# Keys and values of two attention layers made at the start and kept in DRAM; rows of one ffn brought by transfers

**Trace summary.** How to read it: one execution, slowest core, us unless ns; L and a number is a source line. 1 busy time by engine, 2 the same in 40 slices (tenths; PEclk the granted TensorE clock), 3 DMA queues, 4 the chain that set the end, 5 groups by cost and what they waited for, 6 DMA issues and landing times.

```text
span 1145.1 us, 32331 instructions
## 1 busy us (share of the span) xinstructions
PE 1069.4 (93%) x11142; PEld 816.2 (71%) x11172; DVE 872.3 (76%) x2899; ACT 697.8 (61%) x1773; POOL 480.7 (42%) x582
## 2 busy tenths in 40 slices
PE   3579999999999999999999989999898999999999
PEld 2466666666666666665577768887787888878887
DVE  2558888888888888754688889897789999944553
ACT  2247777777777777765344468787555666654443
POOL 2545555556555555512344443332335454411110
PEclk9999999999999999999999999999999999999999
DMA  5112000000000000000000000000000000000000
GB/s 195 38 56 100 2 2 2 2 2 2 2 2 2 2 1 2 2 1 1 1 1 1 1 2 3 3 3 2 2 2 2 3 3 2 3 7 20 16 20 20
DMA packets 19680, 15.22 MB, mean 13 GB/s; under 512 B 9793, under 2 KB 17986, under 8 KB 19138
## 3 DMA queue, kind: packets, MB, share of 16 engines
q1 hardware_dynamic: 19522, 13.17, 3.7%
HBM read 11.03 MB, written 2.10 MB: 11 GB/s over the span
## 4 chain that ended last, share of the span: by engine, by line
PE 70%; DVE 10%; POOL 10%; issue 4%; ACT 3%; DMA 1%; SPq 1%; another core or an unknown queue 0%; DVEq 0%; ACTq 0%; POOLq 0%
PE banks L760 10%; PE banks L1428 6%; PE banks L1442 5%; POOL E L864 5%; PE banks L772 5%; POOL hidd L674 5%; PE banks L1415 4%; PE banks L1401 3%; PE banks L1801 3%; PE banks L1181 3%; PE banks L1779 2%; PE banks L1156 2%; PE banks L1160 2%; DVE f_u L665 2%; PE banks L186 2%
## 5 line engine op out<-in xcount | busy, mean ns | idle before, releaser
L170 POOL TENSOR_TENSOR rstd<-var,minus_half 128x1 f32<-128x1 f32 x192 | 106.2, 553 | 210.5 <-DVE var L163 210.5
L752 PE MATMUL banks<-context,AT 128*128 128x128 f32 x1024 | 131.8, 278 | 0.2
L752 PEld LDWEIGHTS banks<-context,AT 128*128 128x128 f32 x1024 | 124.0, 194 | 0.6
L760 PE MATMUL banks<-B,context 128*64 128x512 f32 x512 | 120.1, 605 | 0.0
L864 POOL TENSOR_TENSOR E<-E,a_rinv 128x512 f32<-128x512 f32 x64 | 66.5, 1060 | 117.7 <-DVE a_rinv L859 117.7
L1494 ACT COPY PT<-banks 128x512 f32<-128x512 f32 x128 | 74.6, 583 | 51.3 <-PE banks L1428 51.1
L814 ACT COPY pack_l_att<-banks 128x512 f32<-128x512 f32 x128 | 75.0, 586 | 47.2 <-PE banks L760 47.2
L805 ACT COPY T<-banks 128x512 f32<-128x512 f32 x128 | 74.9, 586 | 38.1 <-PE banks L752 37.0
L1365 POOL TENSOR_TENSOR Kd<-QK,pack_others 128x512 f32<-128x512 f32 x64 | 67.0, 1048 | 72.9 <-DVE rmax L1556 70.4
L1556 DVE TENSOR_REDUCE rmax<-banks 128x8 f32<-128x512 f32 x128 | 82.5, 686 | 15.4 <-PE banks L1415 15.4
L674 POOL TENSOR_TENSOR hidd<-hidd,f_u 128x512 f32<-128x512 f32 x64 | 81.4, 1272 | 30.4 <-DVE f_u L665 26.4
(11 more groups left out here) (229 smaller groups left out, 2858.6 us busy)
## 6 DMA issues: line engine op xcount, KB each, us to landing
pack_others<-in_others SPq DMA_DIRECT2D x1, 2767.0 KB, 9.1
residual<-in_x SPq DMA_DIRECT2D x8, 256.0 KB, 3.1
context<-in_ctxT SPq DMA_DIRECT2D x8, 256.0 KB, 3.7
pack_l_att<-in_l_att SPq DMA_DIRECT2D x1, 2048.0 KB, 14.4
f_beside<-f_steps SPq DMA_DIRECT2D x128, 0.2 KB
out_x<-residual SPq DMA_DIRECT2D x16, 128.0 KB, 1.8
pack_l_ffn<-in_l_ffn SPq DMA_DIRECT2D x1, 1536.0 KB, 9.3
pack_first<-in_first SPq DMA_DIRECT2D x1, 324.0 KB, 3.0
```

The lines of the kernel that those rows point to most:

```text
L170: self.nc.gpsimd.tensor_tensor(n.rstd[t % 2][:, :], n.var[t % 2][:, :], minus_half[:, :], ALU.pow).then_inc(n.rstd_done, 1)
L752: last = self.nc.tensor.matmul(self.psM[j % 2][:, h * P:(h + 1) * P], self.k["AT"][:, 4 * j + h, :], self.core.ctx(t), start=True, stop=True)
L760: last = self.nc.tensor.matmul(self.psM[m % 2][64 * j:64 * j + 64, :], self.core.ctx(t)[:, 64 * b:64 * b + 64], self.k["B"][:, j, q4:q4 + ...
```

**Old kernel.**

- time, median of 3 (lowest to highest): 1145.82 us (1145.4 to 1147.52)
- profiled execution: time, span: 1147.11 us, 1145.1 us
- TensorE (PE) busy: 1069.4 us, 93% of the span
- VectorE (DVE) busy: 872.3 us, 76%
- ScalarE (ACT) busy: 697.8 us, 61%
- GpSimd (POOL) busy: 480.7 us, 42%
- DMA: 15.22 MB, 2.10 MB of it written to HBM

**Reference program.**

```python
# layer 2's attention; layer 3's is the same without biases, with rope on q and k
kh = (k @ Wk.T + bk).reshape(b, s, NH, DK).transpose(0, 2, 1, 3)   # k = v = ctx_1024
vh = (v @ Wv.T + bv).reshape(b, s, NH, DK).transpose(0, 2, 1, 3)
...
# layer 3's ffn
lt = jax.lax.dynamic_slice_in_dim(x, LORA_TOKEN_INDEX, LORA_DIM, axis=1)
even = lt[:, ::2, :]
odd = lt[:, 1::2, :]
m1 = (even[:, :4, :, None] * odd[:, :4, None, :]).reshape(Bx, Hx, Dx)
...
h = jnp.einsum('bsd,hd->bsh', x, W1) + scale * jnp.einsum('bsd,bhd->bsh', x, m1) + b1
```

**Change tried.** The keys and values of layers 2 and 3 are made for four tiles at once (a chunk) in steps 1 to 8 of the front by a class `Ahead`: one key product for layer 2, two for layer 3 (plain and swapped), four value products per layer. ScalarE copies three results out of PSUM, VectorE multiplies layer 3's keys by the rope tables, GpSimd adds, and four transfers of 256 KB store the chunk in DRAM. In layers 2 and 3 the chunk is loaded again, two chunks ahead, the values into a tile filled beforehand with the zeros and ones around them; TensorE, VectorE and ScalarE no longer make or copy keys and values. Layer 3's queries are now copied by ScalarE, multiplied and added by GpSimd. In layer 3's ffn the rows for the first low-rank product come by two transfers within SBUF instead of a product and a copy. The weights that the early steps need are a pack of their own, loaded ahead of layer 0's ffn weights, and the loads of x and context are issued earlier.

```diff
+    def make_keys2(self, pe, c):
+        pe.wait_ge(self.core.x_ctx_loaded[c], 32)
+        if c == 0:
+            pe.wait_ge(self.loaded, 16)
+            pe.wait_ge(self.core.a0_ready, 1)
+        if c >= 1:
+            pe.wait_ge(self.copied, 3 * c)
+        self.nc.tensor.matmul(self.first, self.k["l2_wkT"], self.context(c), start=True, stop=True)\
+            .then_inc(self.made, 1)
+    def make_values(self, pe, c, n):
+        if n == 0 and c >= 1:
+            pe.wait_ge(self.turned, 2 * c)
+        if n == 1:
+            pe.wait_ge(self.copied, 3 * c + 1)
+        out = (self.second, self.first)[n]
+        for a in range(XCHUNK):
+            last = self.nc.tensor.matmul(out[:, a * P:(a + 1) * P], self.core.ctx(c * XCHUNK + a),
+                                         self.k[("l2_wv", "l3_wv")[n]], start=True, stop=True)
+        last.then_inc(self.made, 1)
+    def make_keys3(self, pe, c):
+        if c >= 1:
+            pe.wait_ge(self.turned, 2 * c - 1)
+        self.nc.tensor.matmul(self.third, self.k["l3_wkT"], self.context(c), start=True, stop=True)\
+            .then_inc(self.made, 1)
+        pe.wait_ge(self.copied, 3 * c + 2)
+        self.nc.tensor.matmul(self.second, self.k["l3_wkrT"], self.context(c), start=True, stop=True)\
+            .then_inc(self.made, 1)
+    def copy(self, act, c, n):
+        to = self.stage[c % 2][n]
+        act.wait_ge(self.made, 5 * c + n + 1)
+        if n == 0 and c >= 2:
+            act.wait_ge(self.stored, 64 * (c - 1))
+        if n == 0:
+            self.nc.scalar.activation(to, self.first, ACT.Identity, bias=self.k["l2_bk"]).then_inc(self.copied, 1)
+        else:
+            self.nc.scalar.copy(to, (self.first, self.second)[n % 2]).then_inc(self.copied, 1)
+    def turn(self, dve, c):
+        for n, bank in enumerate((self.third, self.second)):
+            dve.wait_ge(self.made, 5 * c + n + 4)
+            if n == 0 and c >= 2:
+                dve.wait_ge(self.added, c - 1)
+            self.nc.vector.tensor_tensor(self.parts[c % 2][n], bank.rearrange("p (a s) -> p a s", a=XCHUNK),
+                                         self.k["rope_k"][:, n, :].unsqueeze(1).broadcast_to([P, XCHUNK, P]),
+                                         ALU.mult).then_inc(self.turned, 1)
+    def add(self, pool, c):
+        pool.wait_ge(self.turned, 2 * c + 2)
+        if c >= 2:
+            pool.wait_ge(self.stored, 64 * (c - 1))
+        a, b = self.parts[c % 2]
+        self.nc.gpsimd.tensor_tensor(self.stage[c % 2][3].rearrange("p (a s) -> p a s", a=XCHUNK), a, b, ALU.add)\
+            .then_inc(self.added, 1)
+    def store(self, sp, c):
+        if c >= 1:
+            sp.wait_ge(self.stored, 64 * c)
+        sp.wait_ge(self.copied, 3 * c + 3)
+        sp.wait_ge(self.added, c + 1)
+        keys2, values2, values3, keys3 = self.stage[c % 2]
+        for kept, part in ((self.keys[0, c], keys2), (self.values[0, c], values2),
+                           (self.values[1, c], values3), (self.keys[1, c], keys3)):
+            sp.dma_start(kept, part).then_inc(self.stored, 16)
...
     def tensor(pe, g):
+        c = ahead.chunk(g)
...
+            ahead.make_keys2(pe, c)
...
+            ahead.make_values(pe, c, 0)
...
+            ahead.make_values(pe, c, 1)
...
+        if b3 == 0:
+            pe.wait_ge(ahead.copied, 3 * ahead.CHUNKS)
+            pe.wait_ge(ahead.turned, 2 * ahead.CHUNKS)
...
+            ahead.make_keys3(pe, c)
...
+            act.wait_ge(ahead.stored, 64 * ahead.CHUNKS)
...
+            ahead.copy(act, c, 0)
+            ahead.copy(act, c, 1)
...
+            ahead.copy(act, c, 2)
...
+            dve.wait_ge(ahead.stored, 64 * ahead.CHUNKS)
...
+            ahead.turn(dve, c)
...
+            ahead.add(pool, c)
...
+    def load(self, sp, layers, n):
+        chunks = NT // XCHUNK
+        if n == 0:
+            sp.wait_ge(self.core.filled, FILLED)
+        else:
+            sp.wait_ge(self.loaded, 16 * self.PARTS * n)
+        if n >= 2:
+            kd_ready, pv_done = layers[(n - 2) // chunks].kv_read
+            used = XCHUNK * ((n - 2) % chunks + 1)
+            sp.wait_ge(kd_ready, used)
+            sp.wait_ge(pv_done, used)
+        sp.dma_start(self.K[n % 2], self.keys[n // chunks, n % chunks]).then_inc(self.loaded, 16)
+        kept = self.values[n // chunks, n % chunks].rearrange("p (a j v) -> p a j v", a=XCHUNK, j=2)
+        for b in range(NB):
+            for j in range(2):
+                sp.dma_start(self.V[n % 2][64 * j:64 * j + 64, :, b, j, 0:8, :].rearrange("p a e m -> p a (e m)"),
+                             kept[64 * b:64 * b + 64, :, j, :]).then_inc(self.loaded, 16)
...
-                pool.wait_ge(qk_read, t + 1)
+                pool.wait_ge(q_copied, t + 1)
+                nc.gpsimd.tensor_tensor(qs[p], qs[p], k["rope"], ALU.mult).then_inc(q_turned, 1)
+                pool.wait_ge(q_turned, t + 1)
                 if t >= 2:
                     pool.wait_ge(s_done, 2 * t - 2)
-                    pool.wait_ge(kd_ready, t - 1)
-                nc.gpsimd.tensor_tensor(QK[p][:, :, :], rc[p][:, :, :], rs[p][:, :, :], ALU.add).then_inc(q_ready, 1)
-            pool.wait_ge(q_ready, t + 1)
+                nc.gpsimd.tensor_tensor(Q[p][:, :], qs[p][:, 0, :], qs[p][:, 1, :], ALU.add).then_inc(q_ready, 1)
+            if t % XCHUNK == 0:
+                H.wait_loaded(pool, i, t)
             if t >= 2:
                 pool.wait_ge(s_done, 2 * t - 2)
+            kt = H.K[t // XCHUNK % 2][:, t % XCHUNK * P:(t % XCHUNK + 1) * P]
             nc.gpsimd.tensor_tensor(
                 Kd[p][:, :, :, :],
-                QK[p][:, 1, :].rearrange("p (b k) -> p b k", b=NB).unsqueeze(2).broadcast_to([P, NB, 4, SEQ]),
+                kt.rearrange("p (b k) -> p b k", b=NB).unsqueeze(2).broadcast_to([P, NB, 4, SEQ]),
                 k["jmask"][:, :].unsqueeze(1).unsqueeze(3).broadcast_to([P, NB, 4, SEQ]), ALU.mult)\
...
+    def project_q(pe, t, p):
         pe.wait_ge(core.xT_done, B + t + 1)
         if t == 0:
             before.free(pe, 4)
         if t >= 1:
-            pe.wait_ge(qk_read if rotary else q_ready, t)
-        nc.tensor.matmul(psQK[:, 0:P], k[w + "wqT"][:, :], xT[p][:, :], start=True, stop=True)
+            pe.wait_ge(q_copied if rotary else q_ready, t)
+        last = nc.tensor.matmul(psQK[:, 0:P], k[w + "wqT"][:, :], xT[p][:, :], start=True, stop=True)
         if rotary:
-            nc.tensor.matmul(psQK[:, 2 * P:3 * P], k[w + "wqrT"][:, :], xT[p][:, :], start=True, stop=True)
-            nc.tensor.matmul(psQK[:, 3 * P:4 * P], k[w + "wkrT"][:, :], ctxT, start=True, stop=True)
-        nc.tensor.matmul(psQK[:, P:2 * P], k[w + "wkT"][:, :], ctxT, start=True, stop=True)\
-            .then_inc(qk_done, 1)
-    def project_v(pe, t):
-        for b in range(NB):
-            for j in range(2):
-                last = nc.tensor.matmul(psX[64 * j:64 * j + 64, 2 * P + b * P:2 * P + (b + 1) * P],
-                                        core.ctx(t)[:, 64 * b:64 * b + 64], k[w + "wvT2"][:, j, :],
-                                        start=True, stop=True)
-        last.then_inc(v_done, 1)
...
-                                        PT[p][:, m, 64 * b:64 * b + 64], V[p][:, b, 2 * m:2 * m + 2, :],
+                                        PT[p][:, m, 64 * b:64 * b + 64], V[t // XCHUNK % 2][:, t % XCHUNK, b, :, :, m],
...
-        if live(s, 4) and not rotary:
+        if live(s, 4):
             t, p = s - 4, s % 2
-            act.wait_ge(qk_done, t + 1)
-            if t >= 2:
-                act.wait_ge(s_done, 2 * t - 2)
-                act.wait_ge(kd_ready, t - 1)
-            nc.scalar.activation(QK[p][:, 0, :], psQK[:, 0:P], ACT.Identity, bias=k[w + "bq"][:, :],
-                                 scale=8.0 ** -0.5)
-            nc.scalar.activation(QK[p][:, 1, :], psQK[:, P:2 * P], ACT.Identity, bias=k[w + "bk"][:, :])\
-                .then_inc(q_ready, 1)
+            act.wait_ge(q_done, t + 1)
+            if rotary:
+                if t >= 2:
+                    act.wait_ge(q_ready, t - 1)
+                nc.scalar.copy(qs[p].rearrange("p n s -> p (n s)"), psQK[:, 0:2 * P]).then_inc(q_copied, 1)
+            else:
+                if t >= 2:
+                    act.wait_ge(s_done, 2 * t - 2)
+                nc.scalar.activation(Q[p][:, :], psQK[:, 0:P], ACT.Identity, bias=k[w + "bq"][:, :],
+                                     scale=8.0 ** -0.5).then_inc(q_ready, 1)
...
-            nc.scalar.copy(V[p][:, :, :, 0:8], psX[:, 2 * P:4 * P].rearrange("p (b h e) -> p b h e", b=NB, e=8))\
-                .then_inc(v_copied, 1)
-    def rotate(dve, t, p):
-        qk = psQK[:, 0:2 * P].rearrange("p (a s) -> p a s", a=2)
-        qk_swapped = psQK[:, 2 * P:4 * P].rearrange("p (a s) -> p a s", a=2)
-        dve.wait_ge(qk_done, t + 1)
-        if t >= 2:
-            dve.wait_ge(q_ready, t - 1)
-        nc.vector.tensor_tensor(rc[p][:, :, :], qk, k["rope"][:, 0, :, :], ALU.mult)
```

(180 more changed lines are left out.)

39 lines of the change are left out of this document (10 added, 29 removed).

**Estimate beforehand.** TensorE was taken to bound the kernel almost everywhere behind the start-up, with VectorE full in layer 3's attention. Terms -6 - 13 - 12 + 12 = -19 us gave 1127 us, range 1110 to 1143; faster 0.82.

**Outcome.** The edit cost 1.2% of the run time.

The changed kernel takes 1161.88 us (median; 1156.2 to 1163.28) against 1146.34 us in the same comparison: ratio 1.0122, interval [1.0104, 1.014]. It is slower by about 15 us. The profiled execution has a span of 1161.0 us.

A forecast was written before the change was run, and what follows sets the result against it.

The forecast's parts named there:

- the term for the start-up: Steps 1 to 8 of the front: 28 us of products, half may hide; with waits on copies and stores 12 us stays.
- its other side: Slower, chance 0.12: eight early steps grow 4.5 us each; 1164 us without layer 3's attention gain, 1151 us with it.
- A pass of 512 columns: In the front: 48 added passes of 512 columns at 0.23 us each, part of the 28 us of products.
- The gains: 6 us back in layer 2's attention, 13 us in layer 3's attention and 12 us in layer 3's ffn.
- Layer 2's attention: TensorE loses value and key products; 0.25 us of VectorE's wait is kept, about 0.2 us a tile returns, 6 us.
- Layer 3's attention: Two rotary products leave full VectorE, 0.8 us a tile; GpSimd's longer chain takes 0.4 us, so 13 us comes back.
- Layer 3's ffn: TensorE is full; its selection product of 12.6 us goes and the transfer has a step to land: 12 us less.

**Why the prediction was wrong.**

The forecast was 19 us less; the kernel took 15 us more, ratio 1.0122 [1.0104, 1.014].

**The main cause is the start-up: it became 29.6 us longer (the front ended at 580.1 instead of 550.5 us), and about 20 us of that came from the order of transfers and waits, not from the added work.** With the loads of later chunks (a chunk is four tiles) issued behind the first stores, with one wait shortened by a chunk and the chunks made one step later, the front ended at 559.7 us and the kernel took 1141.76 us, 0.5% less than before, though it made the same products. Part of the 20 us is TensorE's clock, which fell around the waits and with it lengthened the products behind them; no run separates the two. The three waits:

- *The first store stood behind every load.* The change issues all loads of x and context before it, and one of these issues took 4.87 us; that the full queue made it long fits, but no run isolates it. The first chunk's last store went out at 23.93 us and landed 6.25 us later; ScalarE, then TensorE, waited for the staging buffer, and from 25 to 31 us TensorE had no busy time at all. Two tiles whose transposes were 3.7 us apart came to be 15.0 us apart. With the order of the transfers alone changed they were 6.7 us apart, and the time fell from 1.0122 to 1.0053 of the kernel before. The Trainium skill, page "DMA: Bandwidth & Descriptors", section "Queues, rings and completion order", says that each DMA engine takes the descriptors of a ring in order; the late landing agrees with it, 6.25 us for a kind of transfer whose median was 3.2 us.
- *Layer 1's first tile waited for the last store.* The step from tile 7 to tile 8 grew from 14.3 to 19.2 us; the last addition for that store was done 10 us before SyncE issued it, behind small transfers of layer 0's ffn. With the wait cut to the seven chunks that it needs, the step was 13.8 us and the time 1.0076 of before.
- *The first chunks stood ahead of the first tile.* TensorE works in order, so tile 0's transpose moved from 13.3 to 21.7 us, behind two chunks of products, their loads, and VectorE's share of them. With the chunks a step later, and the transfers in the new order, it started at 17.0 us; with the new order alone it had stayed at 21.9 us. The step later was not tried by itself.

**The failed step is the term for the start-up.** The prediction put the added products at 28 us, let half of them hide in TensorE's idle time and took 12 us as what stays, waits on copies and stores included. Half of 28 is 14, so the waits had no price; they and their order made about 20 of the 29.6 us. What was missing was the order: which transfer stands behind which, and which engine's next instruction needs it. The prediction named a store that lands late only as its other side (1151 us if every early step grew by 4.5 us with the later gains kept); the direction of that case came, with another shape: two long waits and a late start rather than eight equal ones.

The work itself came out near what was foreseen (9.2 us left in the best order, 12 foreseen), but for other reasons. A pass of 512 columns was put at 0.23 us, from products with weights of 64 columns; the new ones have 128, and two such passes start 0.86 us apart, 0.43 us each, so that 48 of them are 21 us rather than 11. Against this, the old products got shorter: the same 64 weight products were busy for 14.4 us before and 7.9 us after. In the six steps from tile 1 to tile 7 the new products were busy for 29.5 us, TensorE as a whole only for 9.9 us more, and the steps lost 4.8 us. The lengths fit TensorE's two levels of clock, the lower for about the first 85 us before the change; the prediction has nothing of this, so that the hiding was in part luck.

**The gains had the right sign and were half the size:** 15.3 us against 31. Of the 35 us by which the sum is off in the two traces, the start-up makes 17.6 and the gains 15.7, so that the mended order reached 1141.76 us and not 1127.

- *Layer 2's attention, 6 us foreseen, 2.1 us won.* The step that failed: 0.25 us of VectorE's wait of 0.40 us for the scores would stay. In fact 0.38 us stayed. Before and after, the scores start about 0.15 us behind VectorE's subtraction, which frees their bank, and VectorE waits until enough of them are done. TensorE's 100% was no sign that it set the pace; its products waited in a ring of VectorE's work and the scores, 4.21 us long before and 4.12 us after.
- *Layer 3's attention, 13 us foreseen, 6.1 us won.* The mechanism was right: VectorE lost its two rotary products, and the longer chain on GpSimd took back part, 4.3 us of waiting in 14 tiles for rstd, the factor that normalises a tile. A tile gained 0.26 to 0.33 us rather than 0.40. Part of the rest went at the stage's start: its first residual sum came 21.7 us after the last one of the ffn ahead of it, before 19.8.
- *Layer 3's ffn, 12 us foreseen, 7.1 us won.* The transfers came in time, as foreseen. The price was mis-sized: a product of two passes is busy for 0.39 us but overlaps its neighbours, and taking it away shortened the step by 0.22 us (4.04 to 3.82 us, 32 tiles). With this part alone the kernel took 1142.53 us against 1147.21 us.

What stays open: the cause of the 9.2 us that the start-up still lost in the best order. 3.7 us of them stand ahead of tile 0 and 4.7 in the six steps from tile 1 to 7, which lost about as much after the change; how products, copies and TensorE's clock share these is not shown. A second queue for the stores was not tried.

**What to carry to other kernels.**

Work that "fits into idle time" must be checked for order, not only for length: write down behind which transfers its stores stand, which buffer they free, and which engine's next instruction waits for that buffer; here this order decided between 1.2% slower and 0.5% faster with the same work. Price a removed product by the distance between the starts of its neighbours, not by its busy time, and compare the lengths of unchanged instructions before and after, since TensorE's clock can change with what is added. Don't take an engine at 100% for the bound of a stage while another one waits in a ring with it. After moving work, look for a new wait at the first and the last instance of it.

**What the runs showed of the hardware.**

- The first seven loads took SyncE 0.40 to 0.51 us each to issue; of the next, issued between 4 and 21 us, some took 0.43 us and others up to 4.87 us, the longest when about 7.7 MB had been issued and 4.5 MB moved (292 GB/s over 15.3 us). SyncE was occupied with its first loads until 21.4 us, in the kernel before until 6.7 us.
- TensorE's granted clock fell to its lower level, 1.2 GHz, at about 22.9 us: behind 2.0 us without a product (19.5 to 21.5 us) and ahead of the wait for the store. It stayed at 0.50 through that wait (the row from 25 to 31 us) and rose to 1.00 at about 36.2 us, with products running since 31.1 us. It was low again where the layers meet: 0.79 from 880 to 920 us, before 0.96 in the same change of layers (840 to 880 us). That TensorE idles more in the shortened stages fits this, but no run isolates it.
- The clock's row did not show the lower level at the start of a profile: before the change it reads 1.00 while a ternary product takes 0.61 us, the length that it has at 0.50 in the changed kernel, and still 1.00 from 86 us on, where it takes 0.38 us.
- Two passes over 128 columns were busy for 0.39 us in the trace, and their removal gave 0.22 us a tile, at a granted clock of 1.00.
